# The expert stage in two sets of four experts with blocks taken in turn

## What was changed

A new function, `expert_layers`, takes the place of `two_layers` for the expert stage; the last stage still uses `two_layers`. The experts form two sets of four whose weights are resident together. Within a set the blocks go round: block 0 of each of the four experts, then block 1 of each, and so on; all 56 are unrolled, with token counts loaded into registers once. Inputs have four buffers instead of two, the ReLU output two instead of one. TensorE does the first layer of block n + 1 and the transposes of block n + 2 ahead of the second layer of block n. ScalarE applies the even ReLU slices, VectorE the odd ones. GpSimd makes all its gathers after the first four weight loads, and loads the weights of the second set as each expert of the first has finished its last block.

```diff
--- before.py
+++ after.py
@@ -1581,6 +1581,178 @@
     return part
+def expert_layers(nc, T, C, beside):
+    SETS, FC, R = 4, FF // P, MT
+    NX, NW = 4, J * MT
+    total = EXPERTS * MB
+    per = SETS * MB
+    with Stage(nc) as c:
+        xe = sb(c, nc, "m_xe", [R, NX, J, D])
+        w1 = sb(c, nc, "m_w1", [P, SETS, KC, FF])
+        w2 = sb(c, nc, "m_w2", [P, SETS, FC, D])
+        b1 = sb(c, nc, "m_b1", [P, SETS, FC])
+        b2 = sb(c, nc, "m_b2", [P, SETS, D])
+        xt = sb(c, nc, "m_xt", [P, KC, NW])
+        ht = sb(c, nc, "m_ht", [P, 2, FC, NW])
+        yt = sb(c, nc, "m_yt", [R, 2, J, D])
+        pxt = ps(c, nc, "m_pxt", [P, KC, 512])
+        ph = [ps(c, nc, f"m_ph{n}", [P, 512]) for n in range(2)]
+        py = [ps(c, nc, f"m_py{b}", [P, J, D]) for b in range(2)]
+        w_in = [sem(c, nc, f"m_w_in{n}") for n in range(SETS)]
+        x_in = [sem(c, nc, f"m_x_in{b}") for b in range(NX)]
+        y_out = [sem(c, nc, f"m_y_out{b}") for b in range(2)]
+        names = ("go", "pt", "xt", "h", "even", "odd", "y", "yt", "beside", "read")
+        S = {n: sem(c, nc, "m_s_" + n) for n in names}
+        block = c.enter_context(nc.Block())
+        def place(n):
+            part, w, k = n // per, n % per // SETS, n % SETS
+            return part * SETS + k, k, w
+        def slot_rows(dram, n):
+            e, _, w = place(n)
+            a = (e * MB + w) * NW
+            return dram[a:a + NW, :].rearrange("(p j) d -> p j d", j=J)
+        def load_weights(eng, e):
+            k = e % SETS
+            for out, in_ in ((w1[:, k], T["moe_w1"][e].rearrange("(c p) f -> p c f", p=P)),
+                             (b1[:, k], T["moe_b1"][e]),
+                             (w2[:, k], T["moe_w2"][e].rearrange("(c p) d -> p c d", p=P)),
+                             (b2[:, k], T["moe_b2"][e].partition_broadcast(P))):
+                eng.dma_start(out, in_).then_inc(w_in[k], 16)
+        @block.sync
+        def _(sp):
+            def load(n):
+                after(sp, S["pt"], n - NX + 1)
+                sp.dma_start(xe[:, n % NX], slot_rows(T["slots"], n)).then_inc(x_in[n % NX], 16)
+            for n in range(NX):
+                load(n)
+            for n in range(total):
+                if n + NX < total:
+                    load(n + NX)
+                sp.wait_ge(S["yt"], n + 1)
+                sp.dma_start(slot_rows(T["y"], n), yt[:, n % 2]).then_inc(y_out[n % 2], 16)
+            for b in range(2):
+                sp.wait_ge(y_out[b], 16 * (total // 2))
+        @block.gpsimd
+        def _(pool):
+            for e in range(SETS):
+                load_weights(pool, e)
+            beside(pool, S["beside"], 0, 1)
+            for e in range(SETS, EXPERTS):
+                last = per - SETS + e % SETS
+                pool.wait_ge(S["y"], last + 1)
+                pool.wait_ge(S["yt"], last + 1)
+                load_weights(pool, e)
+            pool.wait_ge(S["beside"], 16 * (ET + 1))
+        @block.tensor
+        def _(pe):
+            def turn(n):
+                pe.wait_ge(x_in[n % NX], 16 * (n // NX) + 16)
+                after(pe, S["xt"], n)
+                for k in range(KC):
+                    for j in range(J):
+                        i = pe.transpose(pxt[:, k, j * R:(j + 1) * R], xe[:, n % NX, j, k * P:(k + 1) * P], C["ident"][0:R, 0:R])
+                i.then_inc(S["pt"], 1)
+            def first(n, tokens):
+                e, k, w = place(n)
+                pe.wait_ge(S["xt"], n + 1)
+                pe.wait_ge(w_in[k], 64 * (e // SETS) + 64)
+                with pe.If(w * NW < tokens[k]):
+                    for f in range(FC):
+                        after(pe, S["odd"] if f % 2 else S["even"], n * (FC // 2) + f // 2)
+                        for c_ in range(KC):
+                            i = pe.matmul(ph[f % 2][:, 0:NW], w1[:, k, c_, f * P:(f + 1) * P], xt[:, c_, :],
+                                          start=(c_ == 0), stop=(c_ == KC - 1))
+                        i.then_inc(S["h"], 1)
+                with pe.Else():
+                    after(pe, S["h"], n * FC)
+                    pe.sem_inc(S["h"], FC)
+            def second(n, tokens):
+                e, k, w = place(n)
+                b = n % 2
+                after(pe, S["yt"], n - 1)
+                with pe.If(w * NW < tokens[k]):
+                    for j in range(J):
+                        for f in range(FC):
+                            if j == 0:
+                                pe.wait_ge(S["odd"] if f % 2 else S["even"], n * (FC // 2) + f // 2 + 1)
+                            i = pe.matmul(py[b][0:R, j, :], ht[:, b, f, j * R:(j + 1) * R], w2[:, k, f, :],
+                                          start=(f == 0), stop=(f == FC - 1))
+                    i.then_inc(S["y"], 1)
+                with pe.Else():
+                    pe.wait_ge(S["even"], (n + 1) * (FC // 2))
+                    pe.wait_ge(S["odd"], (n + 1) * (FC // 2))
+                    after(pe, S["y"], n)
+                    pe.sem_inc(S["y"], 1)
+            pe.wait_ge(S["go"], 1)
+            counts = [pe.value_load(C["tokens"][0:1, e:e + 1], min_val=0, max_val=N) for e in range(EXPERTS)]
+            def tokens(n):
+                part = n // per
+                return counts[part * SETS:part * SETS + SETS]
+            turn(0)
+            first(0, tokens(0))
+            turn(1)
+            for n in range(total):
+                if n + 1 < total:
+                    first(n + 1, tokens(n + 1))
+                if n + 2 < total:
+                    turn(n + 2)
+                second(n, tokens(n))
+        @block.scalar
+        def _(act):
+            for n in range(total + 1):
+                if n < total:
+                    act.wait_ge(S["pt"], n + 1)
+                    if n > 0:
+                        act.wait_ge(S["h"], n * FC)
+                    act.copy(xt[:, :, :], pxt[:, :, 0:NW]).then_inc(S["xt"], 1)
+                if n < total:
+                    after(act, S["y"], n - 1)
+                    for f in range(0, FC, 2):
+                        act.wait_ge(S["h"], n * FC + f + 1)
+                        act.activation(ht[:, n % 2, f, :], ph[f % 2][:, 0:NW], ACT.Relu, bias=b1[:, place(n)[1], f:f + 1])\
+                            .then_inc(S["even"], 1)
+        @block.vector
+        def _(v):
+            for t in (*ph, *py):
+                i = v.memset(t[:, :] if t in ph else t[:, :, :], 0.0)
+            i.then_inc(S["go"], 1)
+            def output(n):
+                v.wait_ge(S["y"], n + 1)
+                after(v, y_out[n % 2], 16 * (n // 2))
+                v.tensor_tensor(yt[:, n % 2], py[n % 2][0:R, :, :], b2[0:R, place(n)[1], :].unsqueeze(1).to_broadcast([R, J, D]),
+                                ALU.add).then_inc(S["yt"], 1)
+            for n in range(total):
+                after(v, S["y"], n - 1)
+                for f in range(1, FC, 2):
+                    v.wait_ge(S["h"], n * FC + f + 1)
+                    v.tensor_scalar(ht[:, n % 2, f, :], ph[f % 2][:, 0:NW], b1[:, place(n)[1], f:f + 1], 0.0, ALU.add, ALU.max)\
+                        .then_inc(S["odd"], 1)
+                if n > 0:
+                    output(n - 1)
+            output(total - 1)
 def two_layers(nc, T, C, name, experts, pairs, tail_block, r, width, source, w1_d, b1_d, w2_d, b2_d, func, store, out_d, beside=None):
@@ -2474,8 +2646,7 @@
             lambda: norm_rows(nc, T, C),
             lambda: lane_sums(nc, T, C, "e0", T["z"], "sums0", HeadGram, ZW),
             lambda: update_and_gate(nc, T, C),
-            lambda: two_layers(nc, T, C, "m0", EXPERTS, MB // 2, MB % 2, MT, D, T["slots"], T["moe_w1"], T["moe_b1"], T["moe_w2"],
-                               T["moe_b2"], ACT.Relu, True, T["y"], source_positions(T, C)),
+            lambda: expert_layers(nc, T, C, source_positions(T, C)),
             lambda: combine_and_project(nc, T, C),
             lambda: edge_attention(nc, T, C, "e2", "hp", lambda i: C["lane_i"][:, i, 0:1] if i < ET else C["lane_i"][:, ET - 1, 1:2],
                                    GH, "sums", "sd1", AttentionSums),
```

## The computation

```python
buf = jnp.zeros((E, C, D), dtype=h.dtype).at[idx, pos_safe].set(x, mode='drop')
hmid = jax.nn.relu(jnp.einsum('ecd,edf->ecf', buf, w1) + b1[:, None, :])
ybuf = jnp.einsum('ecf,efd->ecd', hmid, w2) + b2[:, None, :]
pos_g = jnp.minimum(pos, C - 1)
y_tok = ybuf[idx, pos_g] * (prb * kept)[:, None]
```

## Where the time went without the edit

| what | value |
|---|---|
| time, median of 3 runs | 5244.46 us (5238.04 to 5244.99) |
| the profiled execution: own time / span | 5248.35 us / 5246.6 us |
| expert stage, first weight load to the stage behind | about 1086 to 2125 us of the span |
| TensorE busy (share of the span) | 3450.7 us (66%) |
| VectorE / ScalarE / GpSimd busy | 52% / 33% / 39% |
| filled blocks of experts 0 to 7, by the timeline of TensorE | 2, 2, 7, 2, 7, 7, 1, 1 (29 of 56) |

### Its profile

How to read it: one execution, slowest core, us unless ns; L and a number is a source line. 1 busy time by engine, 2 the same in 40 slices (tenths; PEclk the granted TensorE clock), 3 DMA queues, 4 the chain that set the end, 5 groups by cost and what they waited for, 6 DMA issues and landing times. The chain is left out here.

```text
span 5246.6 us, 54525 instructions
## 1 busy us (share of the span) xinstructions
PE 3450.7 (66%) x14541; PEld 2535.6 (48%) x14542; DVE 2726.0 (52%) x7969; ACT 1732.8 (33%) x3911; POOL 2023.8 (39%) x2037
## 2 busy tenths in 40 slices
PE   6867666646989995477757986966650001059998
PEld 5655445534656663344436765855540001036665
DVE  7899678810000001577757886758778994000101
ACT  2278623324232224555543332323330000012222
POOL 0076567743233300555537620046525421731111
PEclk9977678877999997688888987989985555579999
DMA  7799687623122113677747744768867872831111
GB/s 250 265 333 320 192 271 251 210 73 104 33 68 61 51 31 92 208 219 218 219 162 218 225 163 173 246 230 299 281 244 260 280 262 91 311 136 59 60 48 50
DMA packets 316953, 953.27 MB, mean 182 GB/s; under 512 B 69605, under 2 KB 116938, under 8 KB 303810
## 3 DMA queue, kind: packets, MB, share of 16 engines
q1 hardware_dynamic: 211058, 701.68, 38.5%
q0 software_dynamic: 100208, 222.99, 15.4%
q10 hardware_dynamic: 5472, 26.15, 1.2%
HBM read 495.70 MB, written 486.42 MB: 187 GB/s over the span
## 5 line engine op out<-in xcount | busy, mean ns | idle before, releaser
L1767 ACT ACTIVATE m_ht<-m_ph,m_b 128x448 f32<-128x448 f32 (+1 forms) x608 | 373.5, 654 | 970.0 <-PE m_ph L1710 861.6
L1719 PE MATMUL m_py<-m_w,m_ht 128*112 128x256 f32 (+1 forms) x3136 | 685.0, 379 | 0.0
L1710 PE MATMUL m_ph<-m_xt,m_w 128*128 128x448 f32 (+1 forms) x1568 | 647.9, 572 | 26.6 <-issue 19.6
L1719 PEld LDWEIGHTS m_py<-m_w,m_ht 128*112 128x112 f32 (+1 forms) x3136 | 567.8, 182 | 102.0
L1784 DVE TENSOR_TENSOR m_yt<-m_py,m_b 112x1024 f32<-112x1024 f32 x56 | 68.6, 1224 | 963.6 <-PE m_py L1719 777.5
L1710 PEld LDWEIGHTS m_ph<-m_xt,m_w 128*128 128x128 f32 x1568 | 304.0, 194 | 345.6 <-issue 343.1
L1703 PE MATMUL m_pxt<-k_ident,m_xe 112*128 112x112 f32 (+1 forms) x624 | 98.8, 315 | 424.7 <-DMA m_xe<-t_packed 218.7
L977 POOL DMA_INDIRECT e_msg<-t_z,k_lane_i x235 | 244.8, 1042 | 335.0 <-POOLq L90 226.6
L2349 PE MATMUL s_pc<-s_cnt,k_ones 128*128 128x1 f32 x66 | 19.3, 362 | 473.9 <-DVE s_cnt L2376 401.8
L1703 PEld LDWEIGHTS m_pxt<-k_ident,m_xe 112*128 112x128 f32 (+1 forms) x624 | 84.7, 172 | 457.2 <-DMA m_xe<-t_packed 218.8
L1787 DVE TENSOR_TENSOR m_yt<-m_py,m_b 128x1024 f32<-128x1024 f32 x20 | 24.5, 1224 | 525.3 <-PE m_py L1719 525.3
(11 more groups left out here) (396 smaller groups left out, 8372.5 us busy)
## 6 DMA issues: line engine op xcount, KB each, us to landing
t_sums<-e_run SPq DMA_DIRECT2D x94, 660.0 KB, 3.7
t_sel<-g_row SPq DMA_DIRECT2D x40, 1028.0 KB
s_rows<-t_sel SPq DMA_DIRECT2D x40, 1028.0 KB
f_s<-t_sums SPq DMA_DIRECT2D x47, 660.0 KB
t_hp<-f_hp SPq DMA_DIRECT2D x47, 645.0 KB, 3.1
t_sums<-e_run SPq DMA_DIRECT2D x47, 645.0 KB, 5.8
t_slots<-h_blank ACTq DMA_DIRECT2D x38, 672.0 KB
m_xe<-t_slots SPq DMA_DIRECT2D x57, 448.0 KB
```

What stands on the lines that cost most here:

```text
L1710: i = pe.matmul(ph[f % 2][:, 0:J * r], w1[:, slot, k, f * P:(f + 1) * P], xt[:, k, :], start=(k == 0), stop=(k == KC - 1))
L1719: i = pe.matmul(py[b][0:r, j, :], ht[:, f, j * r:(j + 1) * r], w2[:, slot, f, :], start=(f == 0), stop=(f == FC - 1))
L1767: act.activation(ht[:, f, :], ph[f % 2][:, 0:J * r], func, bias=b1[:, slot, f:f + 1]).then_inc(s_ht, 1)
```

## Timing with the edit

The kernel now needs 2.9% less time.

The changed kernel takes 5093.39 us (5087.77 to 5095.46) against 5244.73 us (5238.04 to 5246.26): a ratio of 0.9712, 95% interval 0.9695 to 0.9729, 151 us less. The forecast was 5120 us with 5095 as the low end of its range.

A forecast was written before the change was run, and what follows sets the result against it. TensorE was taken as the expert stage's limit only while it has tokens. 771 + 15 + 55 + 27 + 27 + 8 = 903 against 1039 us, 136 less, cut to 124 for jumps: 5120 us, 8 times in 10 between 5095 and 5160.

The forecast's parts named there:

- Direction and place: Whole kernel: faster with chance 0.96, same 0.02, slower 0.02; the gain was placed in the expert stage's empty blocks.
- filled blocks: Expert stage: 29 filled blocks at 26.6 us each explain 771 us; losing their back-to-back order would give about 5390 us.
- Weights of the second set: Between the two expert sets: these weights load under the last filled block of the first set.
- a surcharge for jumps: Unrolled expert stage: dearer jumps lower the forecast gain from 136 us to 124.
- slow first layers: Expert stage after gaps: some ten restarts pay a first layer of 14.96 us against 12.19, 27 us in all.
- The exposed empties: Expert stage: empties not hidden cost 55 us in the first set's five rounds, 27 in the second set's six.
- The start: Start of the expert stage: about 15 us.
- the end: End of the expert stage: adds 8 us.
- empty blocks mostly lie beside filled ones, whose second layer can hide them: Expert stage: of three empties in a first-set round one hides, two cost 4.5 us each, plus some 2 us.

## Looking back

### Why the prediction was wrong

**The main cause.** The kernel became faster mainly because an empty block (one past its expert's last token, whose matmuls are skipped; 27 of the 56) became cheap wherever it stands, and not because it was hidden behind a filled one. In the kernel before, an empty took 7.7 to 8.9 us from its ReLUs to those of the next (11.6 to 12.2 for the first of a run), with eight ReLUs on ScalarE (4.31 us), transposes on TensorE (1.75), ScalarE's copy of them (0.91) and TensorE's answer to the copy, which releases the ReLUs (1.4 to 2.6), nearly in series. In the changed kernel it takes 3.5 to 3.7, with four ReLUs on ScalarE (2.21), the copy (0.92) and the answer (0.4 to 0.7), and the transposes beside them; VectorE's share, four ReLUs and the output (2.45 + 1.21), takes as long. With the blocks taken expert after expert again and TensorE's look-ahead undone, the kernel still took 5103.0 us (0.9744, 0.9724 to 0.9764) against 5093.4 (0.9712, 0.9695 to 0.9729).

The stage's length, from the last matmul of the stage ahead to the first of the stage behind, fell by 149.7 us. Read from the timelines, one execution each, as parts were undone step by step:

| undone, one after the other | stage's length, us | step |
|---|---|---|
| nothing | 922.6 | |
| order and look-ahead | 936.0 | 13.5 |
| split of the ReLU, four input buffers | 984.7 | 48.7 |
| counts held in registers, all slices handed over at once | 1023.5 | 38.8 |
| the rest (loops, load issued one block later, one buffer for the ReLU output, two resident experts): the kernel before | 1072.3 | 48.8 |

The steps would differ in another order. With the split of the ReLU alone taken out of the changed kernel the stage grew by 42.0 us, some 29 in the waits of empties and 12.3 in first layers at a lower clock. In the second step itself one empty in each of the five runs of empties waited for its load, 17.5 us in all, and the stage's first layer started 5.6 us earlier; so some 37 of its 48.7 us are the ReLU. In the third step the counts alone made 13.3 us and the hand-over alone 17.5.

**What held.** Direction and place: filled blocks keep their 26.6 us and all of the gain lies in the empties. Weights of the second set are hidden: its first block starts with no idle time behind the first set's last second layer (1492.57 + 13.98 us of matmuls, then 1506.39).

**The sum's steps that failed.** Forecast 5120 us, measured 5093.4, 27 us lower and just below the range (5095 to 5160). Two terms did most of it: a surcharge for jumps, and slow first layers. Counted as the forecast counted, from the first weight load (1087.1) to the first work of the stage behind (1977.0), the stage took 889.9 us against 903 forecast, and the other 12 us were the surcharge:

- "For dearer jumps in the unrolled code" 12 us were added; the jumps cost nothing that shows, and filled blocks still follow each other every 26.6 us. The answer of TensorE in an empty block, which passes through such a jump, takes 0.4 to 0.7 us against the 1.44 taken from the kernel before (where it is 1.4 to 2.6). Not all of that is the unrolling: with the count loaded in each block again, the answer in unrolled code took 1.1 to 1.3 us in most empties. The Trainium skill warns in "Runtime: NRT & Kernel Launch", Instruction fetch mechanics, that a taken branch can wait for its target to be fetched and that kernels therefore prefer full unrolling; the last step of the table has that direction, mixed with other parts, and no such wait can be singled out in these rows.
- The restarts were forecast at 27 us, ten first layers at 14.96 in place of 12.19. Over all 29 first layers the excess is 14 us, as much as in the kernel before with its five restarts (13): after a short gap many came at 12.29, and none but the very first above 14.3. The price of 2.77 us had been read behind a gap of 44 us; the changed kernel's gaps are under 7.
- The exposed empties were forecast at 82 us and cost 75 (from the first first layer, 1105.23, to the last second layer's end, 1965.85, are 860.6 us; less 771.7 for 29 blocks and 14 for restarts). The first set has only four gaps of three empties, not five; the other three empties stand in gaps of two and one. A round of the first set cost 9.4 to 9.7 us beside its restart and not 11, one of the second 5.4 and not 4.5.
- The start took 18 us and not 15, the end 11 and not 8.

That is 12 + 13 + 7 - 6 = 26 of the 27 us.

**The reasoning that failed.** "The change deals the blocks round, so that empty blocks mostly lie beside filled ones, whose second layer can hide them" was the heart of the forecast, and its sum counted one empty of three as hidden, at some 2 us ahead of the filled block's second layer. The count was near: the trace has 2.3 us there (TensorE waits 1.5 us for ScalarE's copy and transposes for 0.96) and 6.8 us for the other two. But this hiding is not what the order and the look-ahead bought. With the look-ahead undone the three cost the same 9.1 us, in one piece, for the ReLUs of the first empty run beside the second layer there too. In the kernel before, with one buffer for the ReLU output, they start 0.1 us after it; the changed kernel has two. Undoing the look-ahead made the stage 12.5 us longer, of which 12.1 are first layers at a lower clock (0.81 to 0.86 in four of them). And dealing round turns four long runs of empties inside the stage into eleven short gaps. The order and the look-ahead together are worth 13.5 us of the 149.7.

**Why no single part explains it.** In the kernel before, TensorE hands the eight slices of an empty to the ReLUs one by one and transposes only behind that. Its wait ahead of the transposes ended with the input load in 13 of 27 empties and with a ReLU in the other 14. With only the slices handed over at once the kernel before took 5244.0 us against 5246.5 (ratio 0.9992, 0.9983 to 1.0002): the load, 4.4 to 4.8 us from its issue, ended the wait in place of the ReLU. The same edit in unrolled code, where the load is issued one block earlier, is worth 17.5 us of the stage's length. So the hand-over pays only together with an earlier load; that it is the load and nothing else of the unrolled code was not run.

**What stays open.** Of the last 48.8 us some 29 lie, by the traces, in the first wait of each of the five runs of empties (6.7 to 7.1 us in the kernel before, 0.9 to 1.1 with the parts above undone). As an estimate from the times of the ReLUs, some 16 of them are the input load, issued one block later in the kernel before, and some 13 the single buffer of the ReLU output; no run changed either alone. That the loops on registers make the rest is only argued. Four input buffers against two were not run alone: the load waits with two, 17.5 us, are read from a trace.

### What to carry to other kernels

Before crediting overlap, take a skipped block as a chain of its own and ask which links run in series: here halving one engine's share, handing work over in one step and loading further ahead together cut it to less than half. When several links end close together, one edit alone can show nothing; undo them step by step from the finished kernel instead. Ask of every overlap what allows it: here a second buffer allowed what there was, and the look-ahead added nothing. Before trusting a step, look what the clock did in it: two single edits here drew 12 us each from slower first layers. Reordering work to hide a wait is worth little once the wait is cheap, and a gap that is moved is still there.

### What the runs showed of the hardware

After the same gap, 3.37 us with 0.93 us of transposes in it, the first layer came at full clock or slower without a pattern that these rows explain. Two such restarts in TensorE's timeline of the changed kernel (L1664 is the transposes, L1675 the first layer), and the stretches of their first layers (PEclk, the granted clock, is the third number from the end):

```profile
1668.18 0.93 PE L1664 MATMUL m_pxt<-k_ident,m_xe 112*128 112x112 f32 x8
1671.55 12.29 PE L1675 MATMUL m_ph<-m_xt,m_w 128*128 128x448 f32 x32 [2.44 <-ACT m_xt L1724]
...
1727.01 0.93 PE L1664 MATMUL m_pxt<-k_ident,m_xe 112*128 112x112 f32 x8
1730.38 13.98 PE L1675 MATMUL m_ph<-m_xt,m_w 128*128 128x448 f32 x32 [2.44 <-ACT m_xt L1724]
```

```profile
1671.50:1683.70 12.20, 12.15 (x33) 6.16 (x34) 3.65 (x5) 2.54 (x4) 0.00 (x0) 1.00 0.41 126
1730.40:1744.20 13.80, 13.80 (x33) 6.74 (x34) 3.58 (x5) 2.54 (x4) 0.00 (x0) 0.88 0.34 110
```

The granted clock of one was 1.00 (2.4 GHz), of the other 0.88, a mean: it stood at 0.50 (1.2 GHz) from 1731.4 to 1734.4 us, after the 2.44 us of waiting and the first microsecond of matmuls. The first layers took 12.29 against 13.98 us. The Trainium skill, "TensorE: Matmul & The Clock Gate", Part 1, says that activity releases the throttle and that the same kernel's count of slow matmuls varies from run to run; this trace shows such a spread within one run, 1.7 us for like gaps. A restart after idle time is therefore a range and not a price: in the changed kernel 0.1 to 2.1 us for all but the first (2.5).
